# Two stages of a fused block: product-key scaling and half of a head sum on GpSimd; attention's constants, rows and group loads issued elsewhere

## The edit

Product keys: ScalarE copies the raw scores from PSUM to `s_` (`raw`), and VectorE searches these. GpSimd multiplies them by the inverse norms into `ex` (`scale`), and ScalarE takes the exponential in place. After each product GpSimd adds heads 4 to 7 onto heads 0 to 3, and TensorE turns and sums four. Attention: the constants are issued by `route` ahead of the first group's load. The SyncE queue sends the rows of maxima in place of GpSimd's, and issues one of the 13 transfers of the next group after each of the first 13 steps of a group. GpSimd's additions of `bo` to `res` follow its scatter.

```diff
-                            for x in range(PK_HEADS):
+                            for x in range(PK_HEADS // 2):
                                 last = nc.tensor.matmul(turned[:, e, t * P:(t + 1) * P], prod[:, t, x, e * P:(e + 1) * P], ident[:],
-                                                        start=x == 0, stop=x == PK_HEADS - 1)
+                                                        start=x == 0, stop=x == PK_HEADS // 2 - 1)
...
+                def raw(k, slot):
+                    act.wait_ge(sc_ok, k + 1)
+                    if not isinstance(k, int) or k > 1:
+                        act.wait_ge(search, (k - 2) * PER_K + 3)
+                        act.wait_ge(scaled, k - 1)
+                    nc.scalar.activation(s_[:, slot], pS[:], ACT.Copy).then_inc(s_ok, 1)
+
                 def exps(k, slot):
-                    act.wait_ge(s_ok, k + 2)
-                    if not isinstance(k, int) or k > 1:
-                        act.wait_ge(prod_ok, k * 2 - 2)
-                    nc.scalar.activation(ex[:, slot], s_[:, slot], ACT.Exp).then_inc(ex_ok, 1)
+                    act.wait_ge(scaled, k + 1)
+                    nc.scalar.activation(ex[:, slot], ex[:, slot], ACT.Exp).then_inc(ex_ok, 1)
 
                 def step(n, b, i, final):
+                    if not (final and i == 3):
+                        exps(n + 1, (i + 1) % 2)
+                    if not (final and i >= 2):
+                        raw(n + 2, i % 2)
                     if i % 2 == 0 and not final:
                         queries(b + 2 + i // 2, i // 2)
-                    if not (final and i >= 2):
-                        exps(n + 2, i % 2)
                     if i % 2 and not final:
                         roots(b + 2 + i // 2)
                         gates(b + 2 + i // 2, i // 2)
 
-                for b in range(2):
-                    queries(b, b)
-                    roots(b)
-                    if b == 0:
-                        exps(0, 0)
-                    gates(b, b)
-                    if b == 0:
-                        exps(1, 1)
+                queries(0, 0)
+                roots(0)
+                raw(0, 0)
+                exps(0, 0)
+                gates(0, 0)
+                queries(1, 1)
+                raw(1, 1)
+                roots(1)
+                gates(1, 1)
                 rounds(act, step)
...
-                with pool.Fori(0, PAIRS // 2) as kk:
-                    for slot in range(2):
-                        k = kk * 2 + slot
+                def scale(k, b, h, slot):
+                    pool.wait_ge(s_ok, k + 2)
+                    pool.wait_ge(inv_ok, b * 2 + 3)
+                    if not isinstance(k, int) or k > 1:
+                        pool.wait_ge(prod_ok, k * 2 - 2)
+                    nc.gpsimd.tensor_tensor(ex[:, slot].rearrange("p t (a k) -> p (t a) k", k=NKEY),
+                                            s_[:, slot].rearrange("p t (a k) -> p (t a) k", k=NKEY),
+                                            inv[:, h, slot * 2 * SETS:(slot + 1) * 2 * SETS].unsqueeze(2).broadcast_to((P, 2 * SETS, NKEY)),
+                                            ALU.mult).then_inc(scaled, 1)
+
+                def step(k, b, i, final):
+                        slot = i % 2
+                        if not (final and i == 3):
+                            scale(k + 1, b + (i + 1) // 2, (i + 1) // 2 % 2, (i + 1) % 2)
                         pool.wait_ge(a0_ok, k + 1)
                         for t in range(2):
                             pool.wait_ge(summed, k * 2 + t + 1)
@@ -885,37 +906,32 @@
                                                     first.broadcast_to(shape), second.broadcast_to(shape), ALU.mult).then_inc(multiplied, 1)
 
                             pool.wait_ge(last_ok, k + 1)
-                            pool.wait_ge(multiplied, k * 2 + t + 1)
+                            pool.wait_ge(multiplied, (k * 2 + t) * 2 + 1)
+                            nc.gpsimd.tensor_tensor(prod[:, t, 0:PK_HEADS // 2], prod[:, t, 0:PK_HEADS // 2],
+                                                    prod[:, t, PK_HEADS // 2:], ALU.add).then_inc(multiplied, 1)
+                            pool.wait_ge(multiplied, (k * 2 + t) * 2 + 2)
                             clipped = prod[:, t, 0, PK_EXP - 1:]
                             nc.gpsimd.tensor_tensor(clipped, clipped, last_w[:, slot, t], ALU.add).then_inc(prod_ok, 1)
 
+                scale(0, 0, 0, 0)
+                rounds(pool, step)
...
-                        dve.wait_ge(s_ok, b * 2 - 1)
+                        dve.wait_ge(scaled, b * 2 - 2)
...
-                def scale(k, b, h, slot):
-                    dve.wait_ge(sc_ok, k + 1)
-                    dve.wait_ge(inv_ok, b * 2 + 3)
-                    if not isinstance(k, int) or k > 1:
-                        dve.wait_ge(ex_ok, k - 1)
-                    nc.vector.tensor_tensor(s_[:, slot].rearrange("p t (a k) -> p (t a) k", k=NKEY),
-                                            pS[:].rearrange("p t (a k) -> p (t a) k", k=NKEY),
-                                            inv[:, h, slot * 2 * SETS:(slot + 1) * 2 * SETS].unsqueeze(2).broadcast_to((P, 2 * SETS, NKEY)),
-                                            ALU.mult).then_inc(s_ok, 1)
...
-                        scale(n + 2, b + (i + 2) // 2, (i + 2) // 2 % 2, i % 2)
...
-                scale(0, 0, 0, 0)
                 pair = Search(0, 0)
                 pair.best()
-                scale(1, 0, 0, 1)
...
+    def load_constants(self, sp, inp, wo):
+        for t, src in ((self.masks, inp["c_masks"]), (wo, inp["Wo"]), (self.bo, inp["bo"].broadcast_to((P, D)))):
+            sp.dma_start(t[:], src).then_inc(self.w_ok, 16)
+
+    def moves(self, g, s):
+
+        out = []
+        for n in range(TERMS):
+            for t, parts, dst in ((0, PARTS_Q, self.q), (1, PARTS_K, self.k)):
+                src = self.rowsT[t, parts[n], bass.ds(g * HPG * HD, HPG * HD), :].rearrange("(h d) s -> d h s", d=HD)
+                out.append((dst[n * HD:(n + 1) * HD, s], src))
+        out.append((self.v[:, s], self.v_pad[bass.ds(g, 1), :, :, :].rearrange("a p t c -> p (a t) c")))
+        return out
+
     def load(self, sp, g, s):
-
-        for t, parts, dst in ((0, PARTS_Q, self.q), (1, PARTS_K, self.k)):
-            for n, part in enumerate(parts):
-                src = self.rowsT[t, part, bass.ds(g * HPG * HD, HPG * HD), :].rearrange("(h d) s -> d h s", d=HD)
-                sp.dma_start(dst[n * HD:(n + 1) * HD, s], src).then_inc(self.g_in[s], 16)
-        sp.dma_start(self.v[:, s], self.v_pad[bass.ds(g, 1), :, :, :].rearrange("a p t c -> p (a t) c")).then_inc(self.g_in[s], 16)
+        for dst, src in self.moves(g, s):
+            sp.dma_start(dst, src).then_inc(self.g_in[s], 16)
...
             def _(sp):
+                operands.load_constants(sp, inp, wo)
                 for stored, value in places.stores:
                     sp.wait_ge(stored, value)
                 sp.nop().then_inc(free, 1)
...
             def _(sp):
-                for t, src in ((masks, inp["c_masks"]), (wo, inp["Wo"]), (bo, inp["bo"].broadcast_to((P, D)))):
-                    sp.dma_start(t[:], src).then_inc(w_ok, 16)
-                sp.wait_ge(g_in[0], G_IN)
-                operands.load(sp, 1, 1)
-                with sp.Fori(1, ROUNDS) as rnd:
+                def place(n, it):
+                    sp.wait_ge(row_ok, n + 2)
+                    sp.nop().then_inc(relay, 1)
+                    s, qt = it // QT % 2, it % QT
+                    for h in range(HPG):
+                        sp.dma_start(q[MROW:MROW + 1, s, h, qt * BLK:(qt + 1) * BLK], mrow[32 * h:32 * h + 1, :]).then_inc(row_in, 16)
+
+                def section(rnd, s, more):
+                    if more:
+                        for n, (dst, src) in enumerate(operands.moves(rnd * 2 + s + 1, 1 - s)):
+
+                            sp.wait_ge(pv, (rnd * 2 + s) * PER + RING + n)
+                            sp.dma_start(dst, src).then_inc(g_in[1 - s], 16)
+                    for it in range(4 * s + AHEAD, 4 * s + AHEAD + (QT if more else QT - AHEAD)):
+                        place(rnd * ITEMS + it, it)
+
+                for it in range(AHEAD):
+                    place(it, it)
+                with sp.Fori(0, ROUNDS - 1) as rnd:
                     for s in range(2):
-
-                        sp.wait_ge(pv, (rnd * 2 + s - 1) * PER + RING)
-                        operands.load(sp, rnd * 2 + s, s)
+                        section(rnd, s, True)
+                section(ROUNDS - 1, 0, True)
+                section(ROUNDS - 1, 1, False)
 
             @block.gpsimd
             def _(pool):
-
-                def place(n, it):
-                    pool.wait_ge(row_ok, n + 2)
-                    pool.nop().then_inc(relay, 1)
-                    s, qt = it // QT % 2, it % QT
-                    for h in range(HPG):
```

(47 more changed lines are left out.)

## What the kernel has to compute

```python
# product keys: 8 heads, 2 sets of 32 keys, 4 kept of each, 4096 tokens
q0, q1 = _l2norm(q[..., :HALF]), _l2norm(q[..., HALF:])
s0 = einsum('bshq,kq->bshk', q0, k0); s1 = einsum('bshq,kq->bshk', q1, k1)
ts0, ti0 = top_k(s0, 4); ts1, ti1 = top_k(s1, 4)
w = softmax(all 16 sums of a ts0 and a ts1)
out = einsum('bshko,bshk->bso', expert_up[idx], gelu(expert_down[idx] . xn) * w)

# attention: 2 sequences of 2048 tokens, 16 heads of 16
scores = where(causal, -inf, einsum('bhqd,bhkd->bhqk', Q, K))
attn = softmax(scores / sqrt(16)); out = attn @ V @ Wo + bo
```

## Baseline

| What | Value |
|---|---|
| Median time of 3 runs | 2242.19 us (2239.13 to 2246.89) |
| The profiled execution's own time | 2248.1 us, span 2246.3 us |
| Busy share of the span: PE, DVE, ACT, POOL | 88%, 64%, 41%, 19% |
| One scaling on VectorE in product keys (L915, 128x1024) | 1.22 us |
| TensorE idle ahead of the attention scores, for nothing that the profile shows | 17.7 us in 2 waits |

### Its profile

One profiled execution on the slowest core, in us unless ns is written; L12 is line 12 of the kernel. 1 busy time (PEld: TensorE's weight loads), 2 busy tenths in 40 slices (PEclk: granted clock), 3 DMA queues, 4 the chain that ended last, 5 costly groups with the idle time before them and its releaser, 6 DMA issues. The chain is left out here.

```text
span 2246.3 us, 34134 instructions
## 1 busy us (share of the span) xinstructions
PE 1986.5 (88%) x10814; PEld 1055.6 (47%) x10814; DVE 1438.7 (64%) x4001; ACT 925.6 (41%) x1172; POOL 429.7 (19%) x404
## 2 busy tenths in 40 slices
PE   4989997999976753899997999799999999899997
PEld 3445554677764431233332333233333334677776
DVE  7467884788885964778775777578777870211111
ACT  3013432433312340166664656456666666212221
POOL 4000000344443556000000101000000005222221
PEclk8899999999988985599998999799999999999999
DMA  4200000000003459001304050401304002523220
GB/s 141 95 0 0 0 0 0 1 1 1 1 1 133 128 151 204 1 1 20 49 8 61 1 67 2 68 1 19 50 8 60 1 1 101 182 87 114 105 87 14
DMA packets 65506, 110.44 MB, mean 49 GB/s; under 512 B 13848, under 2 KB 48926, under 8 KB 62544
## 3 DMA queue, kind: packets, MB, share of 16 engines
q1 hardware_dynamic: 55888, 97.20, 18.1%
q0 software_dynamic: 9472, 11.41, 1.9%
HBM read 71.71 MB, written 40.18 MB: 50 GB/s over the span
## 5 line engine op out<-in xcount | busy, mean ns | idle before, releaser
L1761 DVE TENSOR_REDUCE at_peak<-at_pM 128x1 f32<-128x512 f32 (+3 forms) x1120 | 712.2, 673 | 247.8 <-PE at_pM L1608 138.4
L1711 ACT ACTIVATE at_prob<-at_pS 128x1024 f32<-128x1024 f32 (+3 forms) x640 | 550.2, 897 | 347.6 <-PE at_pS L1634 188.9
L1608 PE MATMUL at_pM<-op_k,op_q 96*128 96x512 bf16 (+3 forms) x1280 | 433.1, 369 | 65.6 <-ACT at_masksb L1700 35.5
L1634 PE MATMUL at_pS<-op_q,op_k 97*128 97x512 bf16 (+3 forms) x1280 | 360.8, 352 | 19.4 <-issue 17.7
L1608 PEld LDWEIGHTS at_pM<-op_k,op_q 96*128 96x128 bf16 x1280 | 118.5, 99 | 452.3 <-DVE at_peak L1761 370.5
L1648 PE MATMUL at_pO<-at_prob,op_v 128*17 128x512 f32 (+3 forms) x2560 | 303.7, 541 | 4.6 <-issue 4.6
L1573 POOL DMA_DIRECT2D op_q<-at_mrow x128 | 61.3, 485 | 900.0 <-ACT at_mrow L1719 894.3
L884 POOL TENSOR_TENSOR pk_prod<-pk_a,pk_ex 128x2048 f32<-128x2048 f32 x32 | 116.3, 3635 | 491.5 <-DVE pk_a L979 463.5
L1634 PEld LDWEIGHTS at_pS<-op_q,op_k 97*128 97x128 bf16 x1280 | 116.3, 99 | 123.5 <-ACT at_prob L1711 37.4
L1977 PE MATMUL me_pH<-me_xT,ex_w 128*128 128x320 f32 x512 | 141.3, 437 | 0.6 <-DVE me_xT L2026 0.6
L1987 PE MATMUL me_pO<-ex_w,me_h 128*128 128x256 f32 x640 | 139.6, 379 | 0.6 <-ACT me_h L2008 0.6
(11 more groups left out here) (233 smaller groups left out, 2466.6 us busy)
## 6 DMA issues: line engine op xcount, KB each, us to landing
ex_w<-in_w SPq DMA_DIRECT2D x16, 1024.0 KB, 8.4
split_rows<-pj_parts SPq DMA_DIRECT2D x32, 384.0 KB, 3.3
op_q<-split_rows SPq DMA_DIRECT2D x48, 256.0 KB, 9.3
op_k<-split_rows SPq DMA_DIRECT2D x48, 256.0 KB, 18.9
moe_in<-ss_empty SPq DMA_DIRECT2D x20, 258.0 KB, 3.8
ex_xe<-moe_in SPq DMA_DIRECT2D x8, 645.0 KB, 4.4
v_padded<-pj_vp SPq DMA_DIRECT2D x32, 136.0 KB, 3.0
op_v<-v_padded SPq DMA_DIRECT2D x8, 544.0 KB, 23.7
```

The source lines that it names most:

```text
L1608: last = nc.tensor.matmul(bank, q[0:MROW, s, h, i * P:(i + 1) * P], k[0:MROW, s, h, ch * BLK:ch * BLK + width], start=True, stop=ch < qt)
L1634: last = nc.tensor.matmul(pS[:, pair, x, r * P:], k[0:ROWS, s, h, kt * P:(kt + 1) * P], q[0:ROWS, s, h, qt * BLK + r * P:(qt + 1) * BLK], ...
L1711: nc.scalar.activation(prob[:, step % RING, pair * 2:pair * 2 + 2, r * P:], pS[:, pair, :, r * P:], ACT.Exp, scale=HD ** -0.5).then_inc(p_ ...
L1761: nc.vector.tensor_reduce(peak[:, heads[0]:heads[0] + n, qs, ch], pM[:, bank_of(it, u), 0:n * width].rearrange("p (h k) -> p h k", h=n), A ...
```

## A guess before measuring

It took VectorE to bound the product-keys loop, GpSimd just under it, and TensorE to be busy nearly all the time in attention afterwards. 2242 - 25 (product keys) - 12 (constants) - 4 (group loads) = 2201 us, range 2180 to 2222.

## On the chip

The edit saved 1.6% of the run time.

The changed kernel takes 2206.32 us (2204.29 to 2208.74), the kernel before 2243.99 us beside it. The ratio is 0.9835, with a 95% interval from 0.9812 to 0.9857: 32 to 42 us faster.

What follows compares the result with a forecast made beforehand.

Steps and rivals of the forecast that it cites:

- The forecast's last step: Attention: TensorE busy nearly all the time afterwards; two waits of some 9 us, perhaps from group loads, give perhaps 4 us.
- The step on product keys: Product keys: half the head sum leaves TensorE, scaling leaves VectorE; 17.5 to 15.2 us a pair, 25 us off in all.
- the estimate: Product keys: GpSimd's pair costs about 14.6 us, each 1024-element addition or scaling 2.15 us, just under VectorE's pair.
- The case for slower: Product keys: GpSimd's additions and scaling cost 3.64 us each, 19 us a pair; attention gives nothing; 2260 us, slower 0.03.
- The step on the constants: Start of attention: constants loaded a stage earlier leave only the first group's load as TensorE's wait; 12 us off.
- GpSimd's issue of rows was off the path after the scatter: Attention: GpSimd's sending of rows was not on the path after the scatter; no term in the sum.

## Afterwards

### Why the total was right and its three terms were not

The forecast was 2201 us, 41 us faster, within 2180 to 2222; the kernel took 2206.3 us, between 32 and 42 us faster. The direction and the sum held. Each of its three terms (25 us from product keys, 12 from the constants, 4 from the group loads) had the right sign and the wrong size. That the errors cancelled is luck.

**The main cause of the gain, 24 of the 43 us between the profiled executions, is that the load of the next group no longer leaves ahead of the jump back to the start of a round.** Before, SyncE issued 13 transfers in 6.5 us the moment the last step of a round was done; the stretches between two of ScalarE's copies of a row of maxima that hold the first two round ends then took 72.30 and 75.49 us, and 62.08 and 61.94 us in the changed kernel. With the 13 transfers sent at once again (the burst) and the rows left in SyncE's queue ahead of them, the kernel took 2212.3 us; with GpSimd sending the rows again alone, 2208.7 us; with both put back, 2239.8 us, and TensorE and VectorE stood for 10.9 and 13.9 us at the first round end with no releaser in the profile.

The kernel before itself shows that it takes the jump as well as the burst. Its loads leave at once at every end of a group, but TensorE's waits of 8.8 and 8.9 us for nothing that the profile shows come only at the two ends where the program jumps back. At the third round end it runs straight on, the load left all the same (below), and that stretch took 56.01 us against 57.61 in the changed kernel; the three group ends within a round took 53.72, 53.15 and 52.60 us against 52.17. So sending a load at once costs 0.4 to 1.6 us where nothing jumps.

```profile
1681.29 2.72 SPq L1309 DMA_DIRECT2D op_q<-split_rows  x6
```

What the engines stand for is, by inference, their next instructions. The transfer queues of the kernel before in the 4 us from 1180 to 1184 us, while TensorE stood (packets, MB, share of 16 engines):

```profile
q1 hardware_dynamic: 142, 0.45, 100.0%
q8 instruction: 1, 0.02, 2.5%
q14 instruction: 1, 0.01, 1.8%
```

The load fills all 16 engines, and the instruction queues move one packet each among it. From 1178 to 1206 us they move seven packets, where the changed kernel's move six from 1158 to 1164 us. In the run with the burst behind the rows, the two queues moved theirs from 1165 to 1167 us, ahead of the load:

```profile
q8 instruction: 1, 0.02, 2.9%
q1 hardware_dynamic: 64, 0.00, 1.6%
q14 instruction: 1, 0.01, 1.5%
```

The Trainium skill states, in "Runtime: NRT & Kernel Launch", section "Instruction fetch mechanics", that a taken branch out of the instructions at hand "forces a DMA fetch of the target page before execution can continue". The traces agree: 3.0 and 3.7 us of such a wait are left on TensorE at the two jumps of the changed kernel, and 8.8 to 10.9 us are seen at the first with a load in front. That packet by packet the refill stood behind the load is not shown.

**The forecast's last step failed: "Afterwards TensorE is busy nearly all the time; the two waits of some 9 us that the group loads may cause give perhaps 4 us."** From ScalarE's first copy of a row of maxima on, attention took 26.8 us less. The two waits were in the page, 17.7 us in sum, and the forecast had the suspect right; it took them at a quarter because TensorE's busy share was high. But VectorE stood for 13.5 us at the first of the two places, and TensorE, once it had gone on, waited 2.1 us for it. The round ends themselves, measured from row copy to row copy, gave 10.2 and 13.6 us, 24 in place of 4.

**The step on product keys, "I take 15.2 us a pair", was mis-sized.** The interval of the products went from 17.48 to 16.74 us, and the stage gave 4 to 10 us where 25 were forecast (9.85 between the two profiled executions); with product keys alone as before the kernel took 2210.6 us. The forecast had the VectorE-bound loop right: the head sum hardly holds VectorE up now, and its scaling of 1.22 us is gone. In the mean of eight pairs that wait was 1.7 us, and not the 3.02 us of the one pair looked at. It left out that GpSimd, with more work, holds VectorE up. The groups by line of VectorE, first of the kernel before from 444.3 to 584 us and then of the changed kernel from 438.8 to 573.6 us:

```profile
L955 DVE SCALAR_TENSOR_TENSOR pk_ex<-pk_rep,pk_ex 128x1024 f32<-128x1024 f32 x8 | 9.8, 1224 | 0.5
...
L988 DVE TENSOR_TENSOR pk_gw<-pk_g,pk_pT 128x512 f32<-128x512 f32 x8 | 5.5, 688 | 13.5 <-PE pk_pT L792 13.5
```

```profile
L971 DVE SCALAR_TENSOR_TENSOR pk_ex<-pk_rep,pk_ex 128x1024 f32<-128x1024 f32 x8 | 17.9, 2233 | 0.5
...
L1004 DVE TENSOR_TENSOR pk_gw<-pk_g,pk_pT 128x512 f32<-128x512 f32 x9 | 6.2, 684 | 1.8 <-PE pk_pT L794 1.8
```

The masking (L955, now L971) ran beside no GpSimd instruction in any of the 16 pairs before. Now it met an addition, a product or the scaling in all but the stage's first pair, and took 2.23 us in the mean of the eight pairs above. So a pair gave back 1.2 us of scaling and 1.5 us of waiting, and lost 1.0 us to the masking and 0.8 us to three small operations with two inputs. Without the additions (half of the head sum left out) the masking took 1.25 us and the interval was 15.31 us, close to the forecast's 15.2; the kernel took 2179.0 us, as the additions at the stage's start and end were gone too. The Trainium skill says in "SBUF — State Buffer", section "Who interferes with whom", that a VectorE instruction with two SBUF inputs contends with a GpSimd instruction that reads SBUF, as its second input comes through a shared read interface, and calls what they share an exclusive lock. By that rule the masking (two inputs) must suffer and the reduction of `z` (L975, one input), which follows it, must not. The trace agrees: beside a GpSimd addition or scaling too, the reduction took 1.22 us, as before.

**GpSimd's own time was near the estimate.** One addition took 2.35 us and one scaling 1.92 us, where the forecast took 2.15 us each from an operation of the same size. The case for slower, in which each costs as much as a product (3.64 us), was far off; GpSimd still had 0.3 to 1.4 us to spare in most pairs.

**The step on the constants, "an estimated 12 us comes off", was half right.** From TensorE's first product of `route`, the stage before attention, to ScalarE's first copy of a row of maxima 6.6 us came off (47.34 to 40.70 us; 40.5 to 41.7 in the six other runs that issue the constants a stage earlier). TensorE's wait ahead of attention, 35.5 us, became 28.8 us, now ended by the first group's load. No run changed the constants alone. The estimate had no row for when that load lands, though the trace of before has one: SyncE waits for that load before it issues the next group's, and it went on 6.3 us before the masks were copied:

```profile
868.42 3.04 SPq L1309 DMA_DIRECT2D op_q<-split_rows  x6
...
874.75 0.42 ACT L1700 ACTIVATE at_masksb<-at_masks 128x256 bf16<-128x256 f32 x1 [31.10 <-DMA at_bo<-in_bo]
```

**"GpSimd's issue of rows was off the path after the scatter" was too simple.** Alone it is worth 2.4 us, no more than the runs spread (2208.7 with GpSimd sending the rows of maxima against 2206.3 us), but with all 13 transfers of a load sent at once it decides 27 us (2239.8 with GpSimd sending against 2212.3 us), since the queue that rows and loads share sets when the load leaves. At the third round end, where the program runs straight on, rows by SyncE cost 1.6 us: 57.6 us, against 56.0 and 56.2 with GpSimd sending (loads spread and at once).

### What to carry to other kernels

Look at what leaves on the DMA queues in the last microseconds before a loop jumps back: here a wait for "issue" at each jump back, on TensorE and at the first also on VectorE, came with a load sent just ahead of it, by inference in front of the refill of instructions. It shrank to 3 or 4 us when the load was issued a few microseconds later or in pieces. Work moved from VectorE or TensorE to GpSimd can be paid for in part by VectorE, where that runs instructions with two SBUF inputs: here 1.8 us a pair of the 2.7 us taken off were lost again. Where the order allows, place the moved work beside VectorE's searches and reductions (0.18 and 1.22 us each, before and after), or add the time that the two engines overlap to the estimate. And a wait that has to end for two reasons is worth only the distance to the second one, which the trace of before often has as the start of something else that waits for it.

### What the runs showed of the hardware that was not expected

- Engines that jump back while 13 transfers of 3.6 MB fill the 16 DMA engines stood for 8.8 to 10.9 us (TensorE) and 13.5 to 13.9 us (VectorE) at the first round end, against 3.0 us on TensorE with quiet queues. A few microseconds decide it: a burst begun 2.3 us before TensorE stopped (1159.43 and 1161.7) held it for 10.9 us, and one begun 2.9 us after it had stopped (1168.04 and 1165.1) for 3.0 us.
- GpSimd and VectorE hold each other up in both directions: a masking of 1.22 us took up to 3.23 us beside an addition, and GpSimd's one-element addition, 0.19 us, took 1.05 us beside the masking, and its large one, 2.35 us, up to 3.21 us.
- The same transfers of 256 KB landed after 5.3 and 6.1 us (medians of those into `q` and `k`) when issued one a step, and after 14.8 and 16.5 us as a burst in the middle of a group.
